# A state-space layer with a gated FFN: second layer norm on VectorE from reloaded rows, weights loaded earlier, new order

## The diff under test

- `layer_norm(1)` on ScalarE (the rows in SBUF times their ratio, into `res1`) is gone. In its place VectorE computes it late, from x as loaded again: subtract the mean, multiply by the scale. `hidden(1, .)` waits for it. x of sequence 0 is now loaded again first.
- The load of the gate and up weights waits for the layer norm of sequence 0 alone, not for that of sequence 1 too.
- All source transfers of sequence 0 are issued by the sync queue; four were issued by ScalarE.
- The lists of calls of TensorE, VectorE, ScalarE and GpSimd are put in another order, with one table load fewer on ScalarE, and the jobs of the PSUM banks are dealt out anew.

```diff
@@ sync
                 for i in range(KC):
                     wait_filled(eng, f"xrT{i}", BATCH - 1)
-                for b in range(BATCH):
-                    eng.wait_ge(ev["xn_ready"][b], 1)
+                eng.wait_ge(ev["xn_ready"][0], 1)
                 eng.dma_start(wgu_raw[:, k], wgu_t[P * k:P * (k + 1)]).then_inc(ev[f"load_gu{k}"], 16)
...
                 for j in range(NJ):
-                    for c in range(1 if b == 0 else 2):
+                    for c in range(2):
                         eng.dma_start(SFK[feature_rows(j, c), :, :, SLOT * j:SLOT * (j + 1)],
                                       SF[:, j, c]).then_inc(ev["tf_in"][b], 16)
...
+            load_x_again(0)
             load_x_again(1)
-            load_x_again(0)
@@ vector
+            def layer_norm_again():
+                eng.wait_ge(ev["ln_ready"][1], 2)
+                chain(tt(ln_var[1][:], rr[1], ratio[1], ALU.mult))
+                eng.wait_ge(ev["x_again"][1], 16)
+                for t in range(NT):
+                    ins = ts(res[1][:, t], xt[1][:, t], mv[1][:, t, 0:1], ln_var[1][:, t:t + 1], ALU.subtract, ALU.mult)
+                ins.then_inc(ev["xn_ready"][1], 1)
+
             def hidden(b, i):
 
                 ps = wait_filled(eng, f"out{i}", b)
+                eng.wait_ge(ev["xn_ready"][b], 1)
...
+            scale_features(0)
             time_products(0)
...
             window(0, 2)
             window(0, 3)
+            scale_features(1)
             convolution(1, "u0", "u1")
-            add_unit(0)
-            add_unit(1)
-            hidden(0, 0)
+            unit_biases()
             hidden(0, 1)
             mask_kernel(1, 0, 0)
+            hidden(0, 0)
+            add_unit(0)
@@ scalar
-            first_sources_by_head()
...
-            layer_norm(1)
...
-            table("trig")
             trig(1)
-            layer_norm(0)
@@ gpsimd
+            norms(1)
+            source_differences(1)
             output_differences(1)
-            source_differences(1)
-            norms(1)
+            split_gate_up(0, 2)
             source_envelopes(1)
             source_features(1)
             gate(0, 0)
-            source_products(1)
             gate(0, 1)
             gate(0, 2)
             gate(0, 3)
+            source_products(1)
             state_sources(1)
-            split_gate_up(0, 2)
@@ tensor
             window_outputs(0, 2)
             window_outputs(0, 3)
             mixed_out(0, 0)
             mixed_out(0, 1)
             source_by_step(1, 0)
             source_by_step(1, 1)
+            source_by_step(1, 2)
             window_kernel(1, 0, 0)
```

More of the change, by code:

```diff
@@ L659, in _ @@
             split_gate_up(1, 0)
-            gate(1, 0)
             hidden_scale(0)
             down_low_parts(0)
-            gated_low_parts(0)
-            out_low_parts(0)
             down_low_parts(1)
             down_low_parts(2)
+            gate(1, 0)
+            out_low_parts(0)
             out_low_parts(1)
+            gated_low_parts(0)
+            gate(1, 1)
             down_low_parts(3)
-            gate(1, 1)
+            gate(1, 2)
+            gated_low_parts(1)
             out_low_parts(2)
+            gate(1, 3)
+            residuals(0, 0)
             down_low_parts(4)
+            gated_low_parts(2)
+            out_low_parts(3)
+            gated_low_parts(3)
             down_low_parts(5)
[L673 to L681, removed]
+            residuals(0, 1)
             hidden_scale(1)
             residuals(1, 0)
+            inner_low_parts(0)
+            output_bias(0, 0)
             inner_low_parts(2)
-            output_bias(1, 0)
             inner_low_parts(1)
-            residuals(0, 1)
             inner_low_parts(3)
             inner_low_parts(4)
+            residuals(1, 1)
+            output_bias(1, 0)
             inner_low_parts(5)
-            residuals(1, 1)
             output_bias(1, 1)
@@ L759, in inputs, with layer_norm @@
                 act(xrh[:, k], ps[:], ACT.Copy).then_inc(ev["xr_hi"][b], 1)
-            def layer_norm(b):
-                eng.wait_ge(ev["ln_ready"][b], 3 - b)
-                eng.wait_ge(ev["xr_ready"][b], NT)
+            def layer_norm():
+                eng.wait_ge(ev["ln_ready"][0], 3)
+                eng.wait_ge(ev["xr_ready"][0], NT)
                 for t in range(NT):
-                    ins = act(res[b][:, t], xr[b][:, t], ACT.Copy, scale=ratio[b][:, t:t + 1])
-                ins.then_inc(ev["xn_ready"][b], 1)
+                    ins = act(res[0][:, t], xr[0][:, t], ACT.Copy, scale=ratio[0][:, t:t + 1])
+                ins.then_inc(ev["xn_ready"][0], 1)
             def feature_high_parts():
@@ L970, in last_gate @@
                 act(gs[0:M, FULL % 2], ps[M:P, :], ACT.Silu).then_inc(ev["gs_last"][b], 1)
[L973 to L978, removed]
             high_parts(HEAD)
@@ L985, in _ @@
             constants()
+            high_parts(GATES)
             step_sizes(0)
-            high_parts(GATES)
+            spreader()
             softplus(0)
+            features(0)
             tap(0, "BC")
-            features(0)
             logarithms(0)
@@ L993, in _ @@
             tanh(0)
+            tap(0, "u0")
             arctan(0)
             table("silu")
+            silu_bc(0)
             gate_silu(0, 1)
-            tap(0, "u3")
-            silu_bc(0)
+            squares(0)
             gate_silu(0, 2)
-            squares(0)
-            gate_silu(0, 3)
-            tap(0, "u0")
             high_bc(0)
+            gate_silu(0, 0)
             token_squares(0)
-            spreader()
             inputs(1, 0)
-            gate_silu(0, 0)
             inputs(1, 1)
             tap(0, "u1")
+            tap(0, "u3")
             trig(0)
-            tap(0, "u2")
+            step_sizes(1)
             table("log")
             source_exponentials(0)
+            tap(0, "u2")
+            state_exponentials(0)
+            softplus(1)
             exponentials(0)
-            tap(1, "u3")
-            step_sizes(1)
             read_input(0)
-            softplus(1)
             tap(1, "BC")
-            first_sources_by_head()
             features(1)
             logarithms(1)
-            state_exponentials(0)
+            table("silu")
+            silu_bc(1)
+            tanh(1)
+            silu_u(0)
+            gate_silu(0, 3)
+            source_by_step(0, 0)
             tap(1, "u2")
-            table("silu")
-            gate_silu(1, 2)
-            silu_bc(1)
+            tokens(0, 0)
+            tap(1, "u3")
+            layer_norm()
             high_bc(1)
@@ L1030, in _ @@
             squares(1)
-            source_by_step(0, 0)
             gate_silu(1, 3)
[L1033 to L1037, removed]
             table("tanh")
             arctan(1)
-            tokens(0, 0)
-            layer_norm(1)
             source_by_step(0, 1)
+            tokens(0, 1)
+            token_squares(1)
+            read_input(1)
+            table("silu")
+            gate_silu(1, 0)
+            gate_silu(1, 2)
@@ L1043, in _ @@
+            tap(1, "u1")
+            source_by_step(0, 2)
+            trig(1)
+            gate_up_high_parts(0)
             table("log")
             source_exponentials(1)
-            tokens(0, 1)
-            table("trig")
-            trig(1)
-            layer_norm(0)
-            source_by_step(0, 2)
+            state_exponentials(1)
+            exponentials(1)
+            gate_up_high_parts(1)
+            tokens(0, 2)
             tap(1, "u0")
             tokens(0, 3)
-            tokens(0, 2)
@@ L1053, in _ @@
[L1053 to L1060, removed]
             table("silu")
             silu_u(1)
-            unit(2)
-            source_by_step(1, 0)
+            unit(0)
             tokens(1, 0)
             hidden_squares(0, 0)
+            unit(1)
+            source_by_step(1, 0)
+            unit(2)
+            tokens(1, 1)
@@ L1067, in _ @@
+            hidden_squares(0, 1)
             unit(3)
-            tokens(1, 1)
+            unit(4)
             source_by_step(1, 1)
-            unit(4)
+            tokens(1, 2)
+            down_high_parts()
             unit(5)
-            hidden_squares(0, 1)
-            down_high_parts()
             unit(6)
-            tokens(1, 2)
+            normed_hidden(0, 0)
+            out_high_parts()
             source_by_step(1, 2)
-            out_high_parts()
+            normed_hidden(0, 1)
@@ L1094, in _ @@
             unit(14)
+            gates(0, 2)
+            inner_high_parts(0, 0)
             unit(15)
+            gated_high_parts(3)
             gates(0, 3)
-            gates(0, 2)
-            gated_high_parts(3)
-            gates(0, 4)
             inner_high_parts(0, 2)
             inner_high_parts(0, 1)
+            inner_high_parts(0, 3)
+            gates(0, 4)
+            unit_outputs(0)
             last_gate(0)
-            unit_outputs(0)
-            unit_outputs(1)
```

(265 more changed lines are left out.)

57 lines of the change are left out of this document (19 added, 38 removed), and 37 rows, old and new, of the table BANK_JOBS.

## The computation

```python
# x: (16, 512, 256); D_MODEL 256, D_INNER 512, 8 heads of 64, state 16, FFN 704
xn = layernorm(x)
zxbcdt = rmsnorm(xn) @ in_proj.T                 # z, u, B, C, dt
u, B, C = silu(causal_conv4(...)); B, C = normalized
# per head, over 512 steps:
#   S = 1/(1 + dt^2 A);  w = S (w - dt A ys + dt B u);  ys = ys + dt w;  o = ys . C
h = xn + ((o + D u) * silu(z)) @ out_proj.T
ffn = silu(rmsnorm(h) @ gate.T) * (rmsnorm(h) @ up.T) @ down.T
# a second, small branch: s = xn @ Win + bin; g = relu(s W1 + b1) . W2 + b2; g @ Wout
out = x + h + ffn + (g @ Wout + bout)
```

## The kernel as it stood

| | |
|---|---|
| time, median of 3 runs | 169.87 us (169.21 to 172.82) |
| profiled execution | 170.48 us, span of its slowest core 168.7 us |
| spans of the 8 cores | 165.1 to 168.7 us |
| TensorE (matmul) busy | 149.6 us, 89% |
| VectorE busy | 127.1 us, 75% |
| ScalarE busy | 110.5 us, 66%, of it 9 table loads 11.5 us |
| GpSimd busy | 99.5 us, 59% |

### Profiler output for the unedited kernel

The page is one execution under the profiler, slowest core; times in us unless marked ns, Lnnn a source line. Parts: engine busy times, 40 slices in busy tenths (PEclk is TensorE's granted clock), DMA queues, the critical chain, the costliest instruction groups (busy, mean ns, idle before and its releaser), DMA issues. The chain is left out here.

```text
span 168.7 us, 3130 instructions; the slowest of 8 cores (165.1 to 168.7 us)
## 1 busy us (share of the span) xinstructions
PE 149.6 (89%) x1042; PEld 123.5 (73%) x1042; DVE 127.1 (75%) x288; ACT 110.5 (66%) x204; POOL 99.5 (59%) x117
## 2 busy tenths in 40 slices
PE   3779888687669999999787999999999999999993
PEld 1248665365457988886666898878889998888992
DVE  0888999899999989999996699799375342213951
ACT  3179898997796999998653697642879831162400
POOL 8780602988042913691799284979999179970000
PEclk9999999999956999999999999999999999999999
DMA  5883130922574000079780250000000000000007
GB/s 118 204 250 24 3 2 1 279 85 41 85 200 110 4 0 4 4 186 235 169 191 3 79 175 0 0 6 0 0 0 4 0 0 0 0 4 0 0 7 242
DMA packets 25455, 11.45 MB, mean 68 GB/s; under 512 B 17568, under 2 KB 24160, under 8 KB 25440
## 3 DMA queue, kind: packets, MB, share of 16 engines
q1 hardware_dynamic: 23328, 11.00, 27.2%
q10 hardware_dynamic: 2112, 0.26, 1.0%
HBM read 6.53 MB, written 1.05 MB: 45 GB/s over the span
## 5 line engine op out<-in xcount | busy, mean ns | idle before, releaser
L575 POOL TENSOR_TENSOR uz<-yw,uz 128x512 f32<-128x512 f32 x8 | 12.0, 1510 | 9.4 <-DVE yw L1220 9.4
L1563 PE MATMUL ps_a<-xrh,w_hi 128*128 128x512 f32 x30 | 12.3, 408 | 3.4 <-ACT xrh L759 2.4
L1392 DVE SCALAR_TENSOR_TENSOR unit_sum<-hk,w,unit_sum 128x512 f32<-128x512 f32 x15 | 14.4, 960 | 1.1 <-ACT hk L730 0.9
L730 ACT ACTIVATE hk<-sf,b1s,w 128x512 f32<-128x512 f32 x16 | 12.7, 806 | 1.1 <-DVE unit_sum L1392 1.1
L1564 PE MATMUL ps_a<-xrh,w_lo 128*128 128x512 f32 x30 | 11.8, 393 | 0.0
L883 ACT ACT_TABLE_LOAD x9 | 11.5, 1283 | 0.2
L1563 PE MATMUL ps_k<-xrh,w_hi 128*128 128x512 f32 x20 | 8.5, 427 | 2.9 <-DVE sf L1156 2.9
L1563 PEld LDWEIGHTS ps_a<-xrh,w_hi 128*128 128x128 f32 x30 | 5.6, 188 | 6.1 <-ACT xrh L759 3.1
L1571 PE MATMUL ps_a<-xrl,w_hi 128*128 128x512 f32 x30 | 9.9, 419 | 0.2 <-DVE xrl L1248 0.2
L1563 PE MATMUL ps_t<-xrh,w_hi 128*128 128x512 f32 x20 | 8.0, 402 | 1.0 <-DVE uz L1273 1.0
L567 POOL TENSOR_TENSOR w_lo<-rows,w_hi 128x352 fp32r<-128x352 f32 x8 | 8.5, 1096 | 0.0
(11 more groups left out here) (393 smaller groups left out, 535.2 us busy)
## 6 DMA issues: line engine op xcount, KB each, us to landing
rows<-wgu_t SPq DMA_DIRECT2D x2, 704.0 KB, 7.3
rows<-x SPq DMA_DIRECT2D x4, 256.0 KB, 5.6
TFK<-wi_t SPq DMA_DIRECT2D x2, 512.0 KB, 6.2
TFK<-tf_all SPq DMA_DIRECT2D x4, 256.0 KB, 3.5
rows<-x SPq DMA_DIRECT2D x2, 512.0 KB, 5.7
wd<-wd_t SPq DMA_DIRECT2D x1, 768.0 KB, 6.8
SFK<-SF SPq DMA_DIRECT2D x12, 64.0 KB, 2.2
TFK<-tf_all SPq DMA_DIRECT2D x4, 192.0 KB, 3.4
```

The costliest lines, as they stand in the source:

```text
L575: pool_tt(zs[b][:, :, at], yw[:, w % 2], zs[b][:, :, at], ALU.mult).then_inc(ev["yg_done"][b], 1)
L730: act(hk[:, r % 2], sf[:], ACT.Relu, bias=b1s[:, r:r + 1], scale=w1[:, r:r + 1]).then_inc(ev["unit_ready"], 1)
L1392: stt(unit_sum[:], hk[:, r % 2], w2[:, r:r + 1], before, ALU.mult, ALU.add).then_inc(ev["unit_added"], 1)
L1563: mm(ps[:], w_hi[:, k, at], xrh[:, k], start=(k == 0), stop=False)
```

## Forecast, written ahead of the run

VectorE was taken to bound the kernel before about 90 us, TensorE from there on. The sum 1.8 + 0.5 + about 0.4 of the gate wait, 2.7 us off 169.9, gave 167.2 us, range 163.5 to 170.8.

## Measured

The edit cost 0.80% of the run time.

| | before | after |
|---|---|---|
| time, median of 10 runs each | 170.14 us | 171.29 us (from 170.28) |
| ratio after to before | | 1.0080, 95% interval 1.0048 to 1.0112 |
| profiled execution, span of its slowest core | 170.48 us, 168.7 us | 170.51 us, 168.7 us |
| ScalarE busy, table loads | 110.5 us, 9 | 107.4 us, 8 |
| TensorE (matmul) busy | 149.6 us | 153.7 us |

The change is slower by 0.8%; a gain of 1.6% was forecast. The two profiled executions took the same time, so their traces show what the new order does at each place, and the medians show what it costs.

What follows compares the result with a forecast made beforehand.

Steps and rivals of the forecast that it cites:

- That VectorE bounds the first 85 us: Before about 90 us VectorE sets the pace, busy for 17.64 of 18 us; no saving of its own.
- Its work stays nearly the same, so moving those items about gives little: VectorE's work ahead of the second sequence's output features stays nearly the same, so reordering it gives little.
- the strongest way to the other side: New orders and PSUM banks make VectorE or TensorE wait before 90 us, or stall the dense 75 us: 4 us, about 171.5.
- the chances: Whole kernel: faster by over 2%, 0.38; within 2%, 0.46; slower by over 2%, 0.16.
- The 1.8 us wait for the output-feature transfers: After the first output projection, TensorE's wait until 89.73 us goes as sources issue in some 5.5 us: 1.8 us gained.
- Up to 0.9 us from earlier gates: TensorE's 0.87 us wait for the gated rows, ahead of the output-feature wait, shrinks: up to 0.9, counted about 0.4 us.
- 5 us less for ScalarE ahead of 90 us, counted as half a microsecond: Before 90 us ScalarE loses four copies, one table load and four DMA issues, about 5 us; VectorE bounds, so 0.5 counted.
- VectorE's late layer norm costs nothing, since it has slack: VectorE's new layer norm, 1 to 2 us, falls late in the kernel where VectorE has slack; no cost counted.
- The clock: Closing earlier holes and the low clock behind them helps only where VectorE isn't what they wait for; no size given.

Runs made afterwards that it cites:

- the halves alone: The changed kernel with only TensorE's first two z projections behind u0 and u2: 171.81, 172.45 us; or only the z weights' split behind the steps: 173.56 us.

## Looking back

### Why the prediction was wrong

The forecast was 167.2 us, a gain of 2.7 us. The change measured 171.29 us, a ratio of 1.008 (1.0048 to 1.0112).

**The main cause.** The new order puts the split of the gate (z) weights ahead of the step sizes on ScalarE and VectorE, and the first z projections ahead of u0 and u2 on TensorE. With both put back, the rest of the change left as it is, this mended kernel took 168.72 us, a ratio of 0.9942 (0.9913 to 0.9971) to the kernel before. That run measures what this one piece of the order cost: 1.4%, more than the whole loss. The traces show two ways in which it cost time.

- VectorE waits 0.1 to 2.3 us for the weights' high part, most on core 3, where ScalarE itself waited 1.36 and 0.75 us for transfers, and all its later work slides.
- TensorE comes to a PSUM bank that still holds B and C and waits 1.7 to 1.9 us there, on all cores. On four of them the clock fell to half in the first 30 us, the transposed rows of the second sequence came late, and VectorE, which sets the pace up to 85 us, waited 1.8 us for them. On the four whose clock held it waited 0.2 us, as in the mended kernel. So it isn't TensorE's wait by itself that costs VectorE time, but the half clock behind it.

On core 3, the slowest, VectorE starts the second sequence's output features at 78.81 us, 3.87 later than in the mended kernel (74.94): 2.31 of it is there at the first log-decay scan (23.15 against 20.84 us), and the other 1.56 is the longer wait for the rows (1.76 against 0.20). The kernel before started them at 76.82.

**That VectorE bounds the first 85 us** was right. With the convolution of B and C moved ahead of the normed rows and sums, so that VectorE waits 0.5 us for the rows on most cores, the kernel took 169.76 us, 1.5 us less than the change, though neither the place of the weights' split nor the amount of work was touched.

**"Its work stays nearly the same, so moving those items about gives little"** is the step that failed. It took a bound on an engine's work for a bound on its time. The work was the same; its idle time was not. Up to the second sequence's output features VectorE of core 3 was busy for 68.60 of 76.82 us before and for 68.08 of 78.81 after. The bound had been read from 17.64 busy us of the 18 from 30 to 48, while this loss arose between 13 and 33 us. The text named such waits as the strongest way to the other side, with 171.5 us, close to the measured 171.29; that closeness is partly luck. It put the waits at 4 us on top of 167.2 (which is 171.2); the piece of order cost 2.6, and the other 1.5 us are gains that didn't come. The range (163.5 to 170.8) and the chances leaned away from it, which was too much trust in an order that differed on every queue.

**The 1.8 us wait for the output-feature transfers** did go. With the gate and up weights' load no longer behind the second layer norm, the eight source transfers issued in 5.23 us on core 3 (8.76 before), and no core waited for output features. But 1.8 us was core 3's figure. Over the eight cores the wait was 0, 0, 0.43, 0.54, 0.89, 0.96, 1.35 and 1.80 us, 0.75 in the mean. The longer a core's span, the longer it was. As the time is that of the slowest core, the sum was right to take it, but it could only be won if that core wasn't made later elsewhere.

**Up to 0.9 us from earlier gates**, counted as 0.4, came to 0.2: the wait for the gated rows is 0.66 us (0.87 before). It is the same in the mended kernel, so VectorE's lateness isn't what holds it up.

**5 us less for ScalarE ahead of 90 us, counted as half a microsecond.** On core 3 its busy time ahead of 90 us fell by 6.6 us (71.66 to 65.09). Near 90 us nothing of it is seen: ScalarE waited 11.1 us there for VectorE's convolution of u0 and u1 (3.2 before).

**VectorE's late layer norm costs nothing, since it has slack.** True of the new order, not of the old. The stretch from the second sequence's first kernel window to the last product was 75.5 us before and 75.6 after. With the functional change alone in the old order (the layer norm between an up projection and a unit's sum) it grew to 77.2 us or more, as ScalarE waited for that sum and TensorE for high parts that ScalarE makes (one group of products took 3.19 us where it had taken 1.39), and the kernel took 170.70 us, a ratio of 1.0034 (1.0002 to 1.0065). So the parts, worth 0.9 us at the start of that window, lost it behind, and a new order was needed there.

**The clock** was said to help only where VectorE isn't waited for. That misses that TensorE feeds VectorE. TensorE's wait of 1.7 to 1.9 us was on all cores, but on four the clock between 17 and 30 us was 0.87 to 0.93. There products of 512 columns started 0.43 us apart instead of 0.23, four transposes took 1.05 us instead of 0.60, and VectorE waited 1.8 us; on the four at 1.00 it waited 0.2. The means of the first kernel window's start were 89.2 us on the first four and 87.4 us on the others. The Trainium skill, "TensorE: Matmul & The Clock Gate", Part 1, section "Wait — 56ns, not 53.3ns?", gives 426.7 ns from start to start for 512 columns at 1.2 GHz and 215.7 ns at 2.4 GHz; the trace, with 0.43 and 0.23 us, agrees with the first and lies a little above the second.

What stays open: with this piece of the order mended, the ratio of 0.9942 is still 1 point short of the forecast 0.984. Part of it is the clock again: on five cores of that kernel it was 0.57 to 0.62 from 30 to 34 us, and their second sequence's first kernel window started at 87.4 us in the mean, against 86.5 on the three that held 1.00. What made the clock fall on some cores and not on others with the same wait, no run shows.

### What to carry to other kernels

An engine that is 98% busy is bound by its work only as long as its neighbours feed it; when all queues are reordered, look for the engine that feeds the busiest one early on, and ask what each moved item makes wait. A piece of order that spans several queues is moved on all of them together: the halves alone gave 171.8 us or more and 173.6 us (kernel before, beside them: 171.1), both together 168.7 (kernel before: 170.0). A wait of TensorE is to be judged by the clock behind it too: here the same wait cost VectorE 0.2 us at full clock and 1.8 at half. And a wait read on the slowest core is to be compared with the other cores first: here it ran from 0 to 1.80 us.

### What the runs showed of the hardware that was not expected

- The same TensorE wait of 1.7 to 1.9 us, at the same place of the program, was followed by half clock within the first 30 us on four cores and by full clock up to 30 us on the other four, in one execution. With this wait at 0.4 us, and 1.1 to 1.7 us of waiting 6 us earlier, all eight stayed at full clock up to 30 us, and five fell right behind (0.57 to 0.62 from 30 to 34 us). The second sequence's first kernel window started 1.8 us later on the first four in the mean (89.2 against 87.4 us), although their first log-decay scans, ahead of the wait, had started within 0.3 us of the others' in the mean (21.7 and 21.5 us).
- Eight source transfers of 64 KB each took 6.9 to 8.8 us to issue, over the cores, right behind two transfers of 704 KB, and 5.2 to 5.4 us when these had gone some 15 us earlier.
